# Earlier key fills, keys normalised on GpSimd, and merged row tiles in the encoder and the first experts

## The edit

In the prologue all four key fills are issued ahead of the maxima (three before), the key weights are loaded ahead of the second half of the context, VectorE normalises its first key tiles ahead of the second half's statistics, GpSimd normalises the four tiles that VectorE took amid the maxima, and the value fills are placed at earlier maxima. In the first experts tokens lie on partitions: the hidden units of four experts (two for each half of the partitions) come from one PSUM bank written by two matmuls of 512 columns; the gates are put on diagonals by ScalarE, and the matmul that turns the hidden units round multiplies by them; all experts then add up in one bank. In the encoder, row tiles of 32 partitions take unmasked keys; the softmax's divisor comes from a column of ones beside the values and divides after the weighted sum, and the bias times the values is a product of its own, added at the end.

```diff
-KEYS_FIRST = 3
+KEYS_FIRST = 4
...
-BESIDE = {3: [("wk", 3)], 5: [("wv", 0)], 6: [("wv", 1)], 9: [("wvo", 0), ("wvo", 2)], 10: [("wv", 2)],
-          12: [("wv", 3)], 13: [("wvo", 4), ("wvo", 6)]}
+BESIDE = {2: [("wv", 0)], 3: [("wv", 1)], 6: [("wvo", 0), ("wvo", 2)], 8: [("wv", 2)], 10: [("wv", 3)],
+          12: [("wvo", 4), ("wvo", 6)]}
...
-HELD_AFTER = {FIRST_MAXIMA[3]: 1, FIRST_MAXIMA[6]: 2}
+HELD_AFTER = {FIRST_MAXIMA[3]: 1, FIRST_MAXIMA[5]: 2}
...
-              + ["f_hT", "f_log", "f_h0", "f_h1", "f_h2", "f_y0", "f_y1", "f_y2", "f_c"]
+              + ["f_hT", "f_log", "f_h0", "f_h2", "f_h1", "f_t0", "f_t2", "f_t1", "f_y"]
...
-              + ["e_hT", "e_qkv", "e_s0", "e_s1", "e_v", "e_p0", "e_p1", "e_o", "e_oT", "e_wo", "e_zT", "e_ff"]
+              + ["e_hT", "e_qkv", "e_s0", "e_s1", "e_v", "e_p0", "e_r", "e_p1", "e_o", "e_oT", "e_wo", "e_zT", "e_ff"]
...
+        def key_normalise(eng, j):
+            for t in range(8 * j, 8 * j + 4):
+                ins = eng.tensor_scalar(xf[:, t, 1:P], xf[:, t, 1:P], mv[:, t, 0:1], rstd[:, t:t + 1], ALU.subtract, ALU.mult)
+            ins.then_inc(k_xf, 1)
...
-            sp.dma_start(wkv_sb[:, 256:1024], A["Wkv"][:, 256:1024]).then_inc(d_wk, 16)
+                if j == 0:
+                    sp.dma_start(wkv_sb[:, 256:1024], A["Wkv"][:, 256:1024]).then_inc(d_wk, 16)
...
-            keep_warm(2)
+            setup(*KEY_FILLS[1])
...
-            setup(*KEY_FILLS[1])
+            setup(*KEY_FILLS[2])
...
-            setup(*KEY_FILLS[2])
+            setup(*KEY_FILLS[3])
...
-            for i in range(3):
+            for i in (0, 2, 1):
                 tl = start(f"f_h{i}")
-                for w in range(2):
-                    for e in range(4 * i, min(4 * i + 4, E + 1)):
-                        o = 256 * w + R * (e - 4 * i)
-                        last = mm(tl[:, o:o + R], fwa[:, (E + 1) * w + e, :], hT[:, 0:R])
+                if i == 2:
+                    last = mm(tl[0:R, 0:2 * P], hT[:, 0:R], early[:, 16 * P:18 * P])
+                else:
+                    for par in range(2):
+                        c = 512 * (2 * i + par)
+                        last = mm(tl[R * par:R * par + R, :], hT[:, 0:R], early[:, c:c + 512])
                 full(last)
-            for i in range(3):
-                tl = start(f"f_y{i}")
-                pe.wait_ge(f_u, i + 1)
-                for e in range(4 * i, min(4 * i + 4, E + 1)):
-                    r, c = R * (e % 2), P * (e // 2 % 2)
-                    last = mm(tl[r:r + R, c:c + P], W0[:, R * e:R * e + R], fwb[:, e, :])
+            turn(5, 6)
+            keep_warm(2)
+            for order, i in enumerate((0, 2, 1)):
+                tl = start(f"f_t{i}")
+                pe.wait_ge(f_u, order + 1)
+                if i == 2:
+                    last = pe.transpose(tl[:, 0:R], W0[0:R, 4 * P:5 * P], ident[0:R, 0:R])
+                else:
+                    for j in range(2):
+                        n = 2 * i + j
+                        pe.wait_ge(f_diagonal, n + 1)
+                        last = mm(tl[:, P * j:P * j + P], W0[:, P * n:P * n + P], W1[:, 1024 + P * n:1024 + P * n + P])
                 full(last)
-            summed("f")
-            keep_warm(2)
-            turn(5, 6)
-            keep_warm(4)
+            tl = start("f_y")
+            for i in (0, 2, 1):
+                pe.wait_ge(read[f"f_t{i}"], 1)
+                experts = (E,) if i == 2 else range(4 * i, 4 * i + 4)
+                for e in experts:
+                    last = mm(tl[0:R, 0:P], W2[:, R * e:R * e + R], fwb[:, e, :], e == 0, e == E - 1)
+            full(last)
+            keep_warm(5)
             turn(6, 7)
             keep_warm(4)
...
             pe.wait_ge(e_q, 1)
+            pe.wait_ge(e_k, 1)
             for i in range(2):
-                pe.wait_ge(e_kx[i], 1)
-                tl = start(f"e_s{i}")
-                for n4 in (2 * i, 2 * i + 1):
-                    o = RG * P * (n4 - 2 * i)
-                    last = mm(tl[:, o:o + RG * P], W1[0:R, P * n4:P * n4 + P], W2[0:R, RG * P * n4:RG * P * (n4 + 1)])
-                full(last)
+                start(f"e_s{i}")
+            for n4 in range(4):
+                for g in range(RG):
+                    rows, positions = slice(32 * g, 32 * g + 32), slice(P * n4, P * n4 + P)
+                    last = mm(bank(f"e_s{g}")[:, positions], W1[rows, positions], W1[rows, 512 + P * n4:512 + P * n4 + P])
+                    if n4 == 3:
+                        full(last)
...
+            keep_warm(1)
             turn(11, 12)
-            keep_warm(3)
             turn(12, 13)
-            keep_warm(2)
             for i in range(2):
-                pe.wait_ge(e_att, i + 1)
+                pe.wait_ge(e_att, 1 + 2 * i)
                 tl = start(f"e_p{i}")
                 for j in range(4):
                     c = P * (4 * i + j)
                     last = pe.transpose(tl[:, P * j:P * j + P], W0[:, c:c + P], ident)
                 full(last)
-            pe.wait_ge(read["e_v"], 1)
+                if i == 0:
+                    pe.wait_ge(read["e_v"], 1)
+                    tl = start("e_r")
+                    for n4 in range(4):
+                        for g in range(RG):
+                            last = mm(tl[32 * g:32 * g + 32, P * n4:P * n4 + P], vk[:, n4, 32 * g:32 * g + 32], relB[:, 4 * g + n4, :])
+                    full(last)
             tl = start("e_o")
-            for c in range(HB):
-                n4, g = divmod(c, RG)
-                if c % 4 == 0:
-                    pe.wait_ge(read[f"e_p{c // 4}"], 1)
-                last = mm(tl[32 * g:32 * g + 32, P * n4:P * n4 + P], vk[:, n4, 32 * g:32 * g + 32], W2[:, 1024 + P * c:1024 + P * c + P])
+            for i in range(2):
+                pe.wait_ge(read[f"e_p{i}"], 1)
+                for n in range(2):
+                    for g in range(RG):
+                        n4, c = 2 * i + n, 4 * i + 2 * g + n
+                        last = mm(tl[32 * g:32 * g + 32, P * n4:P * n4 + P], vk[:, n4, 32 * g:32 * g + 32], W2[:, 1024 + P * c:1024 + P * c + P])
             full(last)
             keep_warm(6)
...
+            setup(*KEY_FILLS[1])
...
-            setup(*KEY_FILLS[1])
+            setup(*KEY_FILLS[2])
...
-            setup(*KEY_FILLS[2])
+            setup(*KEY_FILLS[3])
             held_high(1)
-            key_part(1)
...
                     setup(*fill)
+                if step == FIRST_MAXIMA[3]:
+                    key_part(1)
...
-            for i in range(3):
-                m = R * min(4, E + 1 - 4 * i)
+            for i in (0, 2, 1):
                 tl = filled(act, f"f_h{i}")
-                act.activation(W1[:, 256 * i:256 * i + m], tl[:, 0:m], ACT.Tanh, scale=0.5).then_inc(f_tanh, 1)
-            turn(5, 7)
+                rows, m = (R, P) if i == 2 else (P, 2 * P)
+                act.activation(W1[0:rows, 256 * i:256 * i + m], tl[0:rows, 0:m], ACT.Tanh, scale=0.5).then_inc(f_tanh, 1)
+            turn(5, 6)
+            act.wait_ge(f_gate, 2)
+            for n in range(E // 2):
+                act.mul(W1[:, 1024 + P * n:1024 + P * n + P], ident, sc8[:, 3, n:n + 1]).then_inc(f_diagonal, 1)
+            act.copy(W2[:, 0:256], filled(act, "f_t0")[:, 0:256]).then_inc(read["f_t0"], 1)
+            act.copy(W2[:, R * E:R * E + R], filled(act, "f_t2")[:, 0:R]).then_inc(read["f_t2"], 1)
+            turn(6, 7)
...
             for i in range(2):
-                act.wait_ge(e_max, i + 1)
-                tl = filled(act, f"e_s{i}")
-                for j in range(4):
-                    c = 4 * i + j
-                    ins = act.activation(W0[:, P * c:P * c + P], tl[:, P * j:P * j + P], ACT.Exp,
-                                         bias=s16[:, 0, c:c + 1], accum_out=s16[:, 1, c:c + 1])
-                ins.then_inc(read[f"e_s{i}"], 1)
-            tl = filled(act, "e_p0")
-            act.copy(W2[:, 1024:1536], tl[:, :]).then_inc(read["e_p0"], 1)
+                for g in range(RG):
+                    act.wait_ge(e_max, g + 1)
+                    tl = filled(act, f"e_s{g}")
+                    for n in range(2):
+                        n4, c = 2 * i + n, 4 * i + 2 * g + n
+                        ins = act.activation(W0[:, P * c:P * c + P], tl[:, P * n4:P * n4 + P], ACT.Exp,
+                                             bias=s16[:, 0, 4 * g + n4:4 * g + n4 + 1])
+                    if i == 1 or g == 1:
+                        ins.then_inc(e_att, 1)
+            tl = filled(act, "e_p1")
+            act.copy(W2[:, 1536:2048], tl[:, :]).then_inc(read["e_p1"], 1)
...
+            dve.wait_ge(k_rstd, 3)
+            key_normalise(dve, 0)
             key_stats(1)
-            key_normalise(0)
...
-                if step == FIRST_MAXIMA[3]:
-                    key_normalise(1)
...
-            hidden(0)
             link(dve.scalar_tensor_tensor(sc8[:, 5, :], iota[:, :], idf[:, 1:2], sc8[:, 5, :], ALU.is_equal, ALU.add))
```

(108 more changed lines are left out.)

## The program it belongs to

```python
x = x + _L0_xattn_ref(ctx_1024, _layernorm(x), mask, ...)   # 2048 context + 128 latent keys, 16 heads of 64
x = x + _L0_attn_ref(_layernorm(x), w_qkv, w_proj, b_proj)  # causal, softplus(scores)**2
x = x + _L0_ffn_ref(_layernorm(x), ...)                     # top 2 of 8 swiglu experts, and a shared one
x = x + _L1_xattn_ref(_layernorm(x), ctx_1024)
x = x + _L1_attn_ref(_layernorm(x), ...)                    # encoder block: 16 heads of 8, position bias
x = x + _L1_ffn_ref(_layernorm(x), ...)                     # top 1 of 8 ternary experts, and a shared one

# _L0_ffn_ref, per expert:   silu(x @ w1) * (x @ w3) @ w2
# _L1_attn_ref, attention:   softmax(q k^T) + batch_pos, and that times v
```

## Baseline

| | before |
|---|---|
| time, median of 3 runs | 235.78 us (234.46 to 236.01) |
| profiled execution, its own time | 233.54 us |
| its span on the slowest core | 231.7 us (cores 230.1 to 231.7) |
| PE busy | 217.7 us (94%) |
| DVE busy | 169.7 us (73%) |
| ACT busy | 144.2 us (62%) |
| POOL busy | 65.6 us (28%) |
| chain that ended last, by engine | PE 73%, DVE 11%, ACT 6%, DMA 5%, issue 3% |
| granted TensorE clock of the cores | 0.999 to 1.0 |

### One profiled run, no edit

The page is one execution under the profiler, slowest core; times in us unless marked ns, Lnnn a source line. Parts: engine busy times, 40 slices in busy tenths (PEclk is TensorE's granted clock), DMA queues, the critical chain, the costliest instruction groups (busy, mean ns, idle before and its releaser), DMA issues.

```text
span 231.7 us, 3991 instructions; the slowest of 8 cores (230.1 to 231.7 us)
## 1 busy us (share of the span) xinstructions
PE 217.7 (94%) x1373; PEld 159.1 (69%) x1373; DVE 169.7 (73%) x444; ACT 144.2 (62%) x279; POOL 65.6 (28%) x86
## 2 busy tenths in 40 slices
PE   7869989999999999999999999998999899979995
PEld 2557756888888887878888888865568536455383
DVE  4489869388997898988989968865645634784544
ACT  3548549966799799996988979862553032262020
POOL 4144980798501664205662000000000000000200
DMA  2999914000000000002900000003000000000000
GB/s 62 254 292 209 323 48 181 4 1 0 0 3 1 0 3 1 0 0 79 290 18 1 0 4 0 0 0 105 0 3 0 3 1 0 3 0 0 0 3 6
DMA packets 7091, 11.00 MB, mean 47 GB/s; under 512 B 768, under 2 KB 4512, under 8 KB 6944
## 3 DMA queue, kind: packets, MB, share of 16 engines
q1 hardware_dynamic: 6496, 9.98, 14.6%
q10 hardware_dynamic: 576, 0.77, 1.4%
HBM read 10.72 MB, written 0.03 MB: 46 GB/s over the span
## 4 chain that ended last, share of the span: by engine, by line
PE 73%; DVE 11%; ACT 6%; DMA 5%; issue 3%; POOL 1%; SPq 1%; DVEq 0%; ACTq 0%
PE ps_o L498 25%; PE ps_s L498 23%; PE mx L498 19%; DMA xf<-in_ctx 5%; PE setup L498 4%; DVE probl L431 2%; ACT wvo L1017 1%; ACT prob L1069 1%; DVE arena L1587 1%; PE setup L549 1%; DVE w2q L1258 1%; ACT probh L1075 1%; POOL lrs L1730 1%; DVE stats L1272 1%; ACT arena L1164 1%
## 5 line engine op out<-in xcount | busy, mean ns | idle before, releaser
L1069 ACT ACTIVATE prob<-ps_s,maskb 128x512 f32<-128x512 f32 x68 | 46.9, 690 | 5.9 <-PE ps_s L498 4.0
L1075 ACT CAST probh<-prob 128x512 fp32r<-128x512 f32 x68 | 42.2, 621 | 9.9 <-PE ps_o L498 7.8
L1336 DVE CUSTOM_DVE_ANT_0 junk<-mx,maskrow 128x512 bf16<-128x512 f32 x64 | 41.8, 688 | 7.3 <-PE mx L498 7.2
L431 POOL TENSOR_TENSOR probl<-prob,probh 128x512 fp32r<-128x512 f32 x25 | 32.2, 1292 | 23.4 <-ACT probh L1075 23.4
L498 PE MATMUL ps_o<-warm 128*128 128x512 bf16 x130 | 36.3, 397 | 1.4 <-POOL warm L1692 1.4
L431 DVE TENSOR_TENSOR probl<-prob,probh 128x512 fp32r<-128x512 f32 x43 | 31.9, 745 | 6.2 <-ACT probh L1075 5.8
L498 PE MATMUL ps_s<-Ql,xTh 128*128 128x512 f32 x68 | 27.4, 403 | 0.6 <-ACT prob L1069 0.4
L498 PE MATMUL mx<-xTh,Qh 128*128 128x512 f32 (+1 forms) x80 | 26.7, 392 | 0.3
L498 PE MATMUL ps_s<-Qh,xTl 128*128 128x512 f32 x68 | 26.8, 394 | 0.0
L498 PE MATMUL ps_s<-Qh,xTh 128*128 128x512 f32 x68 | 26.8, 394 | 0.0
L498 PE MATMUL ps_o<-probl,xh 128*128 128x512 f32 x64 | 26.1, 407 | 0.3 <-DVE probl L431 0.3
(11 more groups left out here) (317 smaller groups left out, 356.6 us busy)
## 6 DMA issues: line engine op xcount, KB each, us to landing
w2q<-in_w SPq DMA_DIRECT2D x1, 1152.0 KB, 13.0
xf<-in_ctx SPq DMA_DIRECT2D x2, 512.0 KB, 9.5
xf<-in_ctxT SPq DMA_DIRECT2D x1, 1024.0 KB, 5.9
wkT<-in_ctx SPq DMA_DIRECT2D x1, 1024.0 KB, 7.8
wsq<-in_squares SPq DMA_DIRECT2D x1, 648.0 KB, 10.2
prob<-in_swiglu_out SPq DMA_DIRECT2D x1, 576.0 KB, 4.9
arena<-in_Wkv SPq DMA_DIRECT2D x1, 512.0 KB, 12.7
arena<-in_Wout SPq DMA_DIRECT2D x1, 512.0 KB, 14.0
```

The costliest lines, as they stand in the source:

```text
L431: eng.tensor_tensor(probl[:, n % 3, :], prob[:, n % 3, :], probh[:, n % 3, :].bitcast(F32), ALU.subtract).then_inc(s_pl[low_engine(n)], 1)
L1069: act.activation(prob[:, n % 3, :], ps_s[n % 2][:, :], ACT.Exp, bias=maskb[:, i:i + 1]).then_inc(s_exp, 1)
L1075: act.copy(probh[:, n % 3, :], prob[:, n % 3, :]).then_inc(s_ph, 1)
L1336: mx_done(dve.tensor_tensor_reduce(junk[:, MX_NUMBER[step] % MXB, :], mx[:, :], maskrow[:, 512 * c:512 * c + 512], 1.0, -3.0e38, ALU.add, ...
```

## Expected

The prediction took the unchanged score loop to be bound by TensorE, only starting and ending earlier. Prologue 0.7, token-wise experts 1.3 and encoder 2.0 summed to 4.0 us, from 235.78 to 231.8 us, range 229.5 to 234.6.

## Timing with the edit

The edit saved 1.1% of the run time.

The changed kernel takes 233.62 us (median of 4 runs, 231.94 to 235.9) where the one before took 235.89 in runs beside it (4 runs): ratio 0.9887, interval 0.9839 to 0.9935, so 1.5 to 3.8 us less. The forecast was 4.0 us less. The profiled execution took 234.09 us with a span of 232.3; the slowest core of the trace before had full clock and this one has not, so the two spans are not compared, only their stages.

A forecast was written before the change was run, and what follows sets the result against it.

The forecast's parts named there:

- Faster by over 1%: Whole kernel: the outcome of a time more than 1% below the kernel before, given chance 0.74.
- 0.7 us gained: Prologue: less VectorE and TensorE work and fewer stalls at the fills outweigh later first maxima, 0.7 us net.
- The 0.8 us delay: Prologue: first keys wait for GpSimd's power, statistics and query low part come behind them; first maxima start 0.8 us later.
- The 1.5 us gain: Prologue, among the maxima: 1.11 us less VectorE work, a 1.03 us key fill less on TensorE, fewer stalls.
- 0.6 us from the output: First experts: VectorE's pair weighting and last stacked sum become diagonal matmuls accumulated in one bank, gaining about 0.6 us.
- 0.7 from the queue: Behind the first experts: one fill and a warm matmul fewer ahead of the normalised rows' transpose, gaining about 0.7 us.
- 2.0 us forecast: Encoder rows: masked keys and two normalisations go, some 0.5 us is added before the head output; token-order output 2.0 us earlier.
- The other side that was named: Later query low part and GpSimd's normalisation cost the prologue 2 us, tail returns 1.5: 236.3 us; no separate chance given.

## Afterwards

### Why the prediction had the direction and not the size

**Main cause.** The kernel is 2.3 us faster by the medians (1.5 to 3.8 by the interval) because of its tail. On cores at full clock, that is without a fall of the granted clock, the encoder block takes 16.36 us instead of 17.86, and the stage behind the first experts 11.31 instead of 12.41 because less TensorE work stands ahead of its first transpose; the first experts themselves lose 0.33. That sums to 2.27 us. The encoder's part alone, on the kernel before, took 1.56 us off full-clock cores; the shorter queue of TensorE work with the old experts took 1.03 off its stage. The forecast was 4.0 us, 0.7 + 1.3 + 2.0 for prologue, first experts and encoder. Its direction and range held, but all three came out lower, at some -0.6, +0.8 and +1.5. Faster by over 1%, the likeliest outcome named, is met by a little: 1.1%, interval 0.65 to 1.6.

**Prologue: 0.7 us gained was forecast, some 0.6 lost was measured.** This is the step that failed. The forecast followed the engines (first keys wait for GpSimd's power, so the first maxima come 0.8 us later; less VectorE and TensorE work among the maxima gives 1.5 back) and put at nothing the one line of the diff that moves a load: the key weights, 384 KB, go ahead of the context's second half. With VectorE's order as before and these weights early, the statistics of that half waited for it on all eight cores and started at 13.57 us in the mean, against 12.18 in the kernel before. In the changed kernel VectorE normalises its first keys meanwhile, which hides a part: the statistics start at 14.04 to 16.97 us, four of eight cores waiting 0.53 to 2.24 us for the load; with only the loads and the second key fill put back they start at 13.26 to 14.81 and wait for none. The second key fill, drawn forward, also makes TensorE wait for the key weights (2.58 us on the slowest core), but that hardly shows behind it: from the start of these statistics to the query low part, the VectorE step ahead of the maxima, it is 2.43 us on full-clock cores with the loads early or put back.

Leaving out cores whose clock fell at 13 to 18 us, the loop's first exponential came at 38.16, 38.08 and 37.51 us in the mean of three profiled executions with the new prologue, and at 37.14, 37.15 and 37.62 in three with the old one: 37.92 against 37.30. On these cores the wait for the second half makes 0.24 us of that; the first half's statistics start 0.33 later, and whether the moved load causes it or chance does is open, as single executions overlap. With only the loads and the second fill put back the first exponential came at 37.14. The mean spans of full-clock cores, in runs on one chip, agree: 228.57 us with only these put back, 228.95 with the whole prologue of before (228.60 without the 0.35 us that its tail lost), and 228.80 with the changed prologue and the old experts (229.05 in the changed tail, whose two stages at the experts are 0.25 longer). So by these the moved load and fill cost 0.5 us, and the rest of the prologue's change nothing. The times don't show it: with the loads and the fill put back it is 2.38 us below the kernel before beside it, with the whole change 2.27. The Trainium skill, "DMA: Bandwidth & Descriptors", section "Two DMAs through the same engine are not ordered", says that descriptors within one queue of one DMA engine start in order; the later start of the statistics, 13.57 against 12.18 us, agrees with that.

**The two terms inside it.** The 0.8 us delay was right: with the loads put back the query low part starts 0.77 us later than before, in the mean of eight cores. The 1.5 us gain was too large: from the query low part to the loop's first exponential it is 20.66 us on full-clock cores instead of 21.50 in the mean, 0.84 less. On one core VectorE has 0.86 us less to do up to the last maximum, but is idle 0.45 us longer, because maxima stand behind key transposes ("key turns") and fills in TensorE's order; one turn waits 0.50 us for GpSimd, which takes 3.25 us over the four tiles that cost VectorE 1.11. So even without the load's delay the prologue comes out even.

**First experts: 0.6 us from the output, 0.7 from the queue.** The first had the wrong sign (0.33 lost), the second was too small (1.10 gained). VectorE's weighting did go, but the second matmuls of all nine experts now wait for the gated products: 18 passes in one row, 2.18 us, where before eight ran ahead of the last products and ten (0.99 us) behind. VectorE waits 1.76 us for the result instead of 0.61 us for the stacked sum. The passes also lost an overlap: the 18 start one by one, 0.11 us apart, where the eight before, whose experts alternate between the halves of the 128 partitions, start in pairs, 0.01 us apart, a pair every 0.11 us. With the old experts put back, and the queue left short, the stage took 11.14 us again.

**Encoder: 2.0 us forecast, 1.50 measured.** The mechanism was right, two sizes were off. The head output came about 2.0 us earlier instead of about 2.5. TensorE works without a pause from the first transpose of probabilities to the head output: 0.65 + 1.07 + 0.66 + 1.38 us, of which the bias product of 1.07 stands between the two transposes; that this is where the rest went is read from the trace, and no run shows it alone. And the reciprocal, product and sum cost 0.66 us more than the copy they replace, not 0.5; 0.2 of this came back as a shorter wait of the next matmul.

**The other side that was named.** A prologue that loses 2 us and a tail that gives back 1.5 would have given 236.3 us. The prologue did lose, on two cores of the profiled execution 2.3 us against the same cores before, but those waited 2.24 and 1.33 us for the load, so not mainly by GpSimd, and the tail gave 2.27.

**What hid the sum.** The time is that of the slowest of eight cores, and that is mostly one whose clock fell: in 19 of 24 runs of the kernel before, and in all runs with the changed tail and the old prologue. With that kernel, full-clock cores gained 1.97 us and the median 0.84 (235.18 to 234.34). By full-clock cores the change as it is would be worth 1.3 us, a third of the forecast (230.92 in one set of runs, 229.62 in another); the measured median of four runs says 2.3, with an interval that reaches down to 1.5. That the median equals the sum of the tail's stages is chance. Why the old prologue with the new experts had more cores that fell twice (11 of 72) than the new prologue with its loads put back (5 of 80) is open. So is why the stage behind the first experts, with the same code, took 11.66 us with the old prologue and 11.31 with the new one.

### What to carry to other kernels

When a diff moves a load, list what stands behind it in the same queue and who needs that first: here 384 KB drawn forward for a weight fill delayed the statistics that the maxima stand behind (13.57 against 12.18 us in the same order of work). Work taken from a busy engine counts only up to the next engine that its consumers wait for, so follow the new order to the next wait instead of adding up the durations removed. In a stretch of short waits, read the granted clock of every core too, since one fall cost 1.62 us here, more than any single part of the change gained.

### What the hardware showed

- Behind two waits of 0.40 and 0.36 us between short matmuls the clock went from 2.4 to 1.2 GHz on 5 of 32 profiled cores, and stayed at 2.4 on the others, with the same instructions. The fall cost 1.62 us there (13.09 against 11.47).
- GpSimd takes 2.9 times VectorE's time to subtract and scale four 128x127 tiles by two columns (3.25 against 1.11 us).
- 18 accumulating passes with 64 columns of weights into one bank took 2.18 us and started 0.11 us apart; eight that alternate between the halves of the partitions took 0.66, starting in pairs 0.01 us apart, a pair every 0.11 us.
- With key weights loaded early and the second statistics taken first on VectorE, these wait for their load on all eight cores and start between 11.76 and 15.35 us on the cores of one execution: the landing of one load differs by up to 3.6 us from core to core.
